# Three gated feed-forward layers of a Trainium2 megakernel: last down product in fp32 with tokens on partitions, and router logits made the same way

## The chip, the cores and the metric

The kernel runs on the 8 cores of one Trainium2 chip. Every core has the same program and its own eighth of the batch (8 sequences of 64 tokens, so N = 512 tokens, in T = 4 tiles of 128). The metric is the device time of the slowest core in microseconds. The engines are called as in the profile: PE (TensorE), PEld (its weight loads), DVE (VectorE), ACT (ScalarE), POOL (GpSimd), SP (the queue that issues transfers).

## What is computed

`x` is `[64, 64, 128]` over the whole chip. Six residual steps follow each other, each on a layer norm of `x`: cross attention, a linear attention block with its own feed-forward layer, a mixture of 16 experts with a shared expert, a second cross attention, a self attention, a mixture of 8 experts with a shared expert. The change touches the three feed-forward parts:

```python
# linear attention block
x = layer_norm(x + attn, g1, b1)
ffn = (silu(x @ Wg + bg) * (x @ Wu + bu)) @ Wd + bd          # hidden width 341
return layer_norm(x + ffn, g2, b2)

# first mixture: 16 experts of width 64, shared expert of width 352
shared = (silu(x @ Sg) * (x @ Su)) @ Sd * sigmoid(x @ shared_gate)
rw, sel = top_k(softmax(x @ gate_w.T), 2); rw = rw / rw.sum()
out = sum over experts e of combine[:, e] * ((silu(x @ Eg[e]) * (x @ Eu[e])) @ Ed[e]) + shared

# second mixture: 8 experts of width 256, shared expert of width 256
vals, idx = top_k(sigmoid(x @ Wg), 2); vals = vals / vals.sum()
out = (shared + routed) / 3
```

## The kernel before

The tokens are kept in two layouts: natural (`x`, `xn`, `x1`: tokens on partitions, 128 features along a row) for norms and residual sums, and turned (features on partitions, 512 tokens along a row) for matrix products.

**fp32 by halves.** A wide product is made from three matmuls with fp32r operands: an operand is split into a high part and the remainder (`Xh`/`Xl`, `gh`/`gl`, `Hh`/`Hl`), and high*high, high*low and low*high are summed in PSUM. ACT makes the high part, DVE (for activations) or POOL (for weights) the low part.

**`GatedFFN`** (three instances, `ffns[0..2]`) walks over blocks of 128 hidden columns: 3 blocks for the linear attention, 11 for the first mixture (3 of the shared expert, which are summed apart, then 8), 18 for the second. For block f, `gates(f)` makes the gate (L980) and the up product (L984), three matmuls of 512 columns each. ACT takes the Silu (L1049, `sg`), DVE multiplies with the up product (L1101; L1103 with biases in the linear attention), and for expert blocks a second time with the routing weight (L1115), which gives `h`. ACT then makes `Hh` (`high`, L1043), DVE `Hl` (`low`, L1090), and PE adds `down(f)` into a PSUM bank, turned (L998 to L1000). The program is written in a pipelined order: `down(f - 2)` follows `gates(f)`. Behind the last block, with `keep_busy` matmuls (L135, which only keep PE at work) between them, come the last two `down`, ACT's copy of the sum to SBUF (L1073, or L1075 with the bias), four transposes on PE (L1032), and DVE's two additions to `x` or `x1` (L1768), one for each half of the tokens.

**After the linear attention's feed-forward** PE makes the keys and values of the second cross attention (L260, L266), waits for the two additions, issues 17 `keep_busy` matmuls, and then the transposes of norm 4 (L229). DVE goes through the norms 3 and 4 meanwhile.

**`Router`.** `tensor_logits` makes the logits turned (18 rows, 512 columns, L829 to L831) once both halves of `Xl` (L1526) are there, ACT copies them to SBUF (L846), PE transposes them (L834), and DVE starts with L875 on the top-2 choice. Its result is turned on PE (L840) and becomes `combT`.

**The splits of the weights** into high and low parts run in the first cross attention between its units (`SPLITS`, `split_high` on ACT, `split_low` on POOL), in the order of `splits`: the linear attention's gate and up weights, its three blocks of down weights, the routers' gates, then the mixtures' parts. `Norm.gpsimd` (L211) is POOL's share of a norm.

The output is written by four transfers that SP issues (L1546), two behind each of the last two additions.

Of the kernel before, what the change touches and what calls it, by code (L numbers as in the profile page):

```python
# [25 lines left out]
P = 128  # L26
# [21 lines left out]
SPLITS = ((1, 4, 1, 1, 1, 2, 1, 0), (1, 1, 1, 1, 1, 1, 0, 0))  # L48
# [71 lines left out]
def f32(ap):  # L120
    return ap.bitcast(F32)
# [24 lines left out]
class Shared:  # L146


    def __init__(self, core):
# [10 lines left out]
        self.logitsT = self.h[0:18, 0, :]  # L160
# [631 lines left out]
class Router:  # L792
# [7 lines left out]
    def __init__(self, core, n, E, gates, combT, X, shared_gate):  # L800
# [9 lines left out]
        if n == 0:  # L810
            core.comb = sb("comb", [P, T, P])
        self.C, self.LT = core.comb, core.shared.logitsT
        self.steps = 8 if shared_gate else 5
        (self.prepared, self.lt_done, self.lt_ready, self.logits_done, self.L_ready, self.step, self.act_step,
         self.best_done, self.marked_done, self.comb_ready, self.c_turned, self.c_hi, self.c_lo) = (
            core.sem(pre + s) for s in ("prepared", "lt_done", "lt_ready", "logits_done", "L_ready", "step", "act_step",
# [10 lines left out]
    def tensor_logits(self, pe, ident):  # L827
        (gh, gl), out = self.gates, self.core.bank67[0:18, 0, :]
        pe.matmul(out, gh, self.X.Xh[:, :], start=True, stop=False)  # L829
        pe.matmul(out, gl, self.X.Xh[:, :], start=False, stop=False)  # L830
        pe.matmul(out, gh, self.X.Xl[:, :], start=False, stop=True).then_inc(self.lt_done, 1)  # L831
        pe.wait_ge(self.lt_ready, 1)
# [10 lines left out]
    def scalar(self, act):  # L843
        E, EX = self.E, self.EX
        act.wait_ge(self.lt_done, 1)
        act.activation(self.LT[:, :], self.core.bank67[0:18, 0, :], ACT.Copy).then_inc(self.lt_ready, 1)  # L846
# [14 lines left out]
    def vector(self, dve):  # L861
# [12 lines left out]
        logits = self.core.bank67[:, 1, 0:18 * T].rearrange("p (t e) -> p t e", t=T)  # L874
# [67 lines left out]
class GatedFFN:  # L942
# [3 lines left out]
    def __init__(self, core, n, f0, w0, blocks, X, combT=None, router=None, out_bias=None, out_scale=1.0, apart=0,  # L946
                 apart_to=None, fillers=(3, 3)):
# [4 lines left out]
        self.router, self.out_bias, self.out_scale = router, out_bias, out_scale  # L952
        self.F = len(blocks)

# [18 lines left out]
    def tensor(self, pe, bank_free, ident):  # L973
# [20 lines left out]
        def down(f):  # L994
            k, r = self.blocks[f], self.blocks[f]["rows"]
            pe.wait_ge(self.h_lo, f0 + f + 1)
# [3 lines left out]
            pe.matmul(out, k["dh"], b["Hl"][0:r, f % 2, :], start=False, stop=f in (self.apart - 1, self.F - 1))\  # L1000
              .then_inc(self.down_done, 1)

# [3 lines left out]
        for f in range(self.F):  # L1006
# [6 lines left out]
            if f >= 2:  # L1013
                down(f - 2)
                if f in self.makers:
                    weights(f)
# [18 lines left out]
    def scalar(self, act, meanwhile={}):  # L1035
# [3 lines left out]
        def high(f):  # L1039
            r = self.blocks[f]["rows"]  # L1040
            act.wait_ge(self.h_ready, f0 + f + 1)
            after(act, self.down_done, f0 + f - 1)
            act.activation(b["Hh"][0:r, f % 2, :], b["h"][0:r, f % 2, :], ACT.Copy).then_inc(self.h_hi, 1)  # L1043

        for f in range(self.F):
# [7 lines left out]
            if f > 0:  # L1053
                high(f - 1)
            if self.apart and f == self.apart + 2:
                act.wait_ge(self.down_done, f0 + self.apart)
# [9 lines left out]
        high(self.F - 1)  # L1066
        if self.apart:
            act.wait_ge(self.apart_added, 1)
        act.wait_ge(self.down_done, f0 + self.F)
        for h in range(2):  # L1070
            at = slice(HALF * h, HALF * h + HALF)
            if self.out_bias is None:
                op = act.activation(b["y"][:, at], c.bank45[:, 1, at], ACT.Copy, scale=self.out_scale)  # L1073
            else:
# [9 lines left out]
    def vector(self, dve):  # L1084
# [8 lines left out]
        for f in range(self.F):  # L1093
# [12 lines left out]
            if f > 0:  # L1106
                low(f - 1)
# [808 lines left out]
```

## Time and profile before

| | us |
|---|---|
| median of 3 runs (lowest, highest) | 222.05 (221.29, 222.1) |
| the profiled execution: its own time | 221.54 |
| the profiled execution: span of the slowest core (all cores) | 219.7 (218.3 to 219.7) |
| PE busy in the span | 197.0 (90%) |
| DVE busy | 148.8 (68%) |
| ACT busy | 117.5 (53%) |
| POOL busy | 80.0 (36%) |

The span runs from the first to the last instruction of a core; the profiled execution's own time is 1.84 us more. All rows below are from core 3, the slowest, in microseconds from the span's start. A matmul record's duration is modelled and includes the way through the array: 512 columns show as about 0.39, while the next one starts 0.23 later. A matmul on plain fp32 operands has two records in the trace; one on fp32r operands and a transpose have one.

### The profile page before, as it was taken

To read this page: it belongs to the slowest core of one execution; us is meant where nothing else is said; L and a number is where in the kernel's file an instruction comes from. 1 tells how busy PE (TensorE), PEld (TensorE's weight loads), DVE (VectorE), ACT (ScalarE), POOL (GpSimd) and SP (SyncE) were. 2 spreads that over 40 slices of the span, in tenths; PEclk is the share of its full clock that TensorE was granted. 3 is DMA by queue.
4 is the path that set the end of the run, shared out by engine and by line. 5 is a ranking of instruction groups with operands and counts; after the bars stand their busy time and mean duration, and the time that the engine had idled before them with its cause. 6 is when DMAs were issued, how large, how long until landed. Compare 5 with 4: busy or idle time off the path is not lost. (4 is left out here: it accounts for less than half of the span.)

```text
span 219.7 us, 4341 instructions; the slowest of 8 cores (218.3 to 219.7 us)
## 1 busy us (share of the span) xinstructions
PE 197.0 (90%) x1617; PEld 125.1 (57%) x1617; DVE 148.8 (68%) x384; ACT 117.5 (53%) x217; POOL 80.0 (36%) x83
## 2 busy tenths in 40 slices
PE   8688999888989988999889999988888899999992
PEld 3465567364646366787334666642453668888851
DVE  1577674757368769978464677487646688878871
ACT  2257878164556165675434787517741755464631
POOL 4496779212402229110069756627902000000000
PEclk9999999999999999999999999999999999999999
DMA  5729856300000000000000240000000000000001
GB/s 115 233 94 259 257 157 159 131 0 3 0 0 0 3 3 0 0 0 0 0 3 0 72 115 37 3 0 0 3 3 0 3 0 1 0 0 0 3 1 48
DMA packets 5301, 9.37 MB, mean 43 GB/s; under 512 B 1184, under 2 KB 2592, under 8 KB 5280
## 3 DMA queue, kind: packets, MB, share of 16 engines
q1 hardware_dynamic: 4992, 9.05, 14.6%
q8 instruction: 13, 0.21, 0.4%
q10 hardware_dynamic: 288, 0.05, 0.1%
q14 instruction: 8, 0.07, 0.1%
HBM read 8.83 MB, written 0.26 MB: 41 GB/s over the span
## 5 line engine op out<-in xcount | busy, mean ns | idle before, releaser
L135 PE MATMUL bank<-busy 128*128 128x512 bf16 x143 | 37.5, 392 | 1.0 <-POOL busy L1551 1.0
L1049 ACT ACTIVATE work_a<-bank 128x512 f32<-128x512 f32 (+1 forms) x29 | 17.2, 598 | 23.4 <-PE bank L980 23.4
L1497 POOL TENSOR_TENSOR moe_l<-raw,moe_h 128x768 fp32r<-128x768 f32 (+1 forms) x15 | 26.3, 1760 | 9.4 <-ACT moe_h L1492 9.3
L211 POOL TENSOR_TENSOR rstd<-ve,power 128x2 f32<-128x2 f32 x16 | 11.2, 709 | 49.5 <-DVE ve L189 49.5
L554 DVE TENSOR_REDUCE mneg<-bank 128x8 bf16<-128x1024 f32 x16 | 19.6, 1224 | 9.7 <-PE bank L394 6.2
L1090 DVE TENSOR_TENSOR work_b<-ffn_h,work_b 128x512 fp32r<-128x512 f32 (+2 forms) x32 | 22.9, 716 | 2.2 <-ACT work_b L1043 2.1
L135 PEld LDWEIGHTS bank<-busy 128*128 128x128 bf16 x143 | 13.7, 103 | 15.5 <-issue 4.3
L1043 ACT ACTIVATE work_b<-ffn_h 128x512 fp32r<-128x512 f32 (+2 forms) x32 | 20.1, 627 | 4.3 <-DVE ffn_h L1115 3.6
L1101 DVE TENSOR_TENSOR work_a<-work_a,bank 128x512 f32<-128x512 f32 x24 | 16.5, 687 | 7.6 <-PE bank L984 7.3
L414 PE MATMUL bank<-spread,K 64*128 64x256 f32 x128 | 21.1, 408 | 0.5 <-DVE K L278 0.5
L325 POOL TENSOR_TENSOR spread<-Q,masks 128x512 f32<-128x512 f32 (+1 forms) x16 | 18.4, 1178 | 3.1 <-DVE spread L325 3.1
L1115 DVE TENSOR_TENSOR ffn_h<-work_a,bank 128x512 f32<-128x512 f32 x24 | 16.3, 680 | 0.0
L998 PE MATMUL bank<-work_b,moe_h 128*128 128x512 f32 (+2 forms) x32 | 13.7, 428 | 2.4 <-DVE work_b L1090 2.1
L980 PE MATMUL bank<-Xh,moe_h 128*128 128x512 f32 (+2 forms) x32 | 13.2, 411 | 0.2 <-ACT work_a L1049 0.2
L984 PE MATMUL bank<-Xh,moe_h 128*128 128x512 f32 (+2 forms) x32 | 12.7, 396 | 0.0
L984 PE MATMUL bank<-Xl,moe_h 128*128 128x512 f32 (+2 forms) x32 | 12.7, 396 | 0.0
L980 PE MATMUL bank<-Xl,moe_h 128*128 128x512 f32 (+2 forms) x32 | 12.6, 395 | 0.0
L980 PE MATMUL bank<-Xh,moe_l 128*128 128x512 f32 (+2 forms) x32 | 12.6, 395 | 0.0
L984 PE MATMUL bank<-Xh,moe_l 128*128 128x512 f32 (+2 forms) x32 | 12.6, 395 | 0.0
L1000 PE MATMUL bank<-work_b,moe_h 128*128 128x512 f32 (+2 forms) x32 | 12.6, 393 | 0.0
L999 PE MATMUL bank<-work_b,moe_l 128*128 128x512 f32 (+2 forms) x32 | 12.6, 392 | 0.0
L518 ACT ACTIVATE work_a<-bank,mask_bias 128x1024 f32<-128x1024 f32 x8 | 8.9, 1114 | 6.8 <-PE bank L424 6.8
(195 smaller groups left out, 397.9 us busy)
## 6 DMA issues: line engine op xcount, KB each, us to landing
raw<-in_moe_g SPq DMA_DIRECT2D x4, 384.0 KB, 3.9
raw<-in_moe_u SPq DMA_DIRECT2D x4, 384.0 KB, 4.0
raw<-in_moe_d SPq DMA_DIRECT2D x4, 384.0 KB, 3.2
xattn_W<-in_xattn_W SPq DMA_DIRECT2D x2, 320.0 KB, 7.0
rows<-in_rows SPq DMA_DIRECT2D x1, 640.0 KB, 7.9
la_w<-in_la_w SPq DMA_DIRECT2D x1, 533.0 KB, 4.2
ctxT<-in_ctxT SPq DMA_DIRECT2D x2, 256.0 KB, 7.1
raw<-in_moe_g SPq DMA_DIRECT2D x1, 320.0 KB, 6.6
```

What stands on the lines that cost most here:

```text
L135: pe.matmul(bank, self.busy[:, :], cols(self.busy[:, :], 1, 4), start=True, stop=True)
L325: eng.tensor_tensor(to, q.unsqueeze(len(q.shape) - 1).broadcast_to(to.shape), mask.unsqueeze(len(q.shape)).broadcast_to(to.shape), ALU.mult)\
L414: op = pe.matmul(self.score_banks(u)[:, v, at:at + HALF], self.kv.K[head_rows(v), u * SK:u * SK + SK], q[:, at:at + HALF], start=half == 0 ...
L554: dve.tensor_reduce(b["mneg"][:, u % 2, :].rearrange("p (a g) -> p a g", a=2)[:, :, 0:PAIRS // 2], c.bank01[:, :, :].rearrange("p a (g k) ...
L980: op = pe.matmul(c.bank01[0:r, f % 2, :], w, xs[:, :], start=start, stop=xs is X.Xl)
L984: op = pe.matmul(c.bank23[0:r, f % 2, :], w, xs[:, :], start=start, stop=xs is X.Xl)
L1043: act.activation(b["Hh"][0:r, f % 2, :], b["h"][0:r, f % 2, :], ACT.Copy).then_inc(self.h_hi, 1)
L1049: act.activation(b["sg"][0:r, f % 2, :], c.bank01[0:r, f % 2, :], ACT.Silu, bias=0.0 if k["bg"] is None else k["bg"]).then_inc(self.sg_rea ...
L1090: dve.tensor_tensor(b["Hl"][0:r, f % 2, :], b["h"][0:r, f % 2, :], f32(b["Hh"][0:r, f % 2, :]), ALU.subtract).then_inc(self.h_lo, 1)
L1101: op = dve.tensor_tensor(to, b["sg"][0:r, i, :], c.bank23[0:r, i, :], ALU.mult)
L1115: dve.tensor_tensor(b["h"][0:r, i, :], b["hm"][0:r, i, :], c.bank45[0:r, 0, :], ALU.mult)\
L1497: pool.tensor_tensor(lo, w, f32(hi), ALU.subtract).then_inc(lo_done, 1)
```

## The change

- The last block of each mixture is no longer split into halves and no longer summed in the turned bank. `natural(f, t)` multiplies `h` itself (fp32, 128 tokens of tile t as the stationary operand) with the fp32 down weights (128 columns), straight into the natural layout, in the banks that the block before the last has left free.
- The turned sum of the other blocks is copied by ACT as before, but then is multiplied by the identity and added on top of `natural` in the same PSUM tiles. The factor 1/3 of the second mixture moves from ACT's copy to DVE's addition.
- In the linear attention all three blocks are natural: no `high`, `low`, ACT copy or transposes are left. Its bias `bd` is spread by one matmul and one ACT copy to `down_bias`, and added to `b1_all` on POOL. Three splits of down weights go.
- `tensor_logits` takes the tokens as the stationary operand, 12 matmuls of 18 columns; two tiles wait for each half of `Xl`. The ACT copy and the 4 transposes go.
- PE's second key matmul now waits for the two additions; the 17 `keep_busy` matmuls stay behind the values. In the first mixture the last block's weight matmul comes ahead of `down(8)`. `keep_busy` matmuls at the ends: from 3 and 3 to 2 in the mixtures, from 1 and 0 to 0 in the linear attention; ahead of norm 2, 12 become 11.

```diff
-SPLITS = ((1, 4, 1, 1, 1, 2, 1, 0), (1, 1, 1, 1, 1, 1, 0, 0))
+SPLITS = ((1, 1, 1, 1, 1, 2, 1, 0), (1, 1, 1, 1, 1, 1, 0, 0))
...
+    def tensor_logits(self, pe):
+        (gh, gl), X = self.gates, self.X
         for t in range(T):
-            op = pe.transpose(self.core.bank67[:, 1, 18 * t:18 * t + 18], self.LT[:, P * t:P * t + P], ident[0:18, 0:18])
+            if t % 2 == 0:
+                pe.wait_ge(X.ready, X.count(t // 2))
+            at = slice(P * t, P * t + P)
+            for tokens, gates in ((X.Xh, gh), (X.Xh, gl), (X.Xl, gh)):
+                first = t == 0 and gates is gh and tokens is X.Xh
+                op = pe.matmul(self.core.bank67[:, 0, 18 * t:18 * t + 18], tokens[:, at], gates, start=first,
+                               stop=tokens is X.Xl, skip_group_check=True)
         op.then_inc(self.logits_done, 1)
...
+        def natural(f, t):
+            pe.wait_ge(self.h_ready, f0 + f + 1)
+            r, h = self.blocks[f]["rows"], self.h_of(f)
+            return pe.matmul(self.natural_tile(t), h[:, P * t:P * t + P], self.blocks[f]["d"],
+                             start=f == self.halved and t % 2 == 0, stop=False, skip_group_check=True)
...
         pe.wait_ge(self.sg_ready, f0 + self.F - 1)
-        for f, fillers in zip((self.F - 2, self.F - 1), self.fillers):
-            c.keep_busy(pe, c.bank01[:, self.F % 2, :], fillers)
-            down(f)
-        if self.apart:
-            pe.wait_ge(self.apart_scaled, T)
+        pe.wait_ge(self.hm_ready, f0 + self.F - 1)
+        c.keep_busy(pe, self.natural_bank(0), self.fillers)
+        if self.halved:
+            down(self.halved - 1)
+        if self.natural_ready is not None:
+            self.natural_ready(pe)
+        for f in range(self.halved, self.F - 1):
+            for t in range(T):
+                natural(f, t)
         for h in range(2):
-            pe.wait_ge(self.y_ready, 2 * self.n + h + 1)
-            for i in range(2):
-                at = HALF * h + P * i
-                op = pe.transpose(c.bank67[:, h, P * i:P * i + P], b["y"][:, at:at + P], ident[:, :])
+            for t in (2 * h, 2 * h + 1):
+                op = natural(self.F - 1, t)
+            if self.halved:
+                pe.wait_ge(self.y_ready, 2 * (self.n - 1) + h + 1)
+                for t in (2 * h, 2 * h + 1):
+                    op = pe.matmul(self.natural_tile(t), b["y"][:, P * t:P * t + P], ident[:, :], start=False, stop=True,
+                                   skip_group_check=True)
             op.then_inc(self.turned, 1)
...
-            if f > 0:
+            if 0 < f <= self.halved:
                 high(f - 1)
...
+                pool.wait_ge(down_bias_ready, 1)
+                pool.tensor_tensor(b1_all, b1_all, down_bias[:, :], ALU.add).then_inc(x1_scaled, 1)
...
-                for k in range(NCK):
-                    kv[1].tensor_keys(pe, k)
+                kv[1].tensor_keys(pe, 0)
+                pe.wait_ge(ffn_added, 2)
+                kv[1].tensor_keys(pe, 1)
                 for k in range(NCK):
                     kv[1].tensor_values(pe, k)
-                pe.wait_ge(ffn_added, 2)
                 core.keep_busy(pe, core.bank67[:, 0, :], 17)
```

PE's instructions behind the last `gates` of the second mixture (`work_b` is `Hh` and `Hl`, `OT` the turned sum, `raw` the unsplit down weights). Before:

```order
L135 MATMUL bank<-busy 128x512 x2
L998 MATMUL bank<-work_b,moe_h 128x512 [waits ffn_h_lo]
L999 MATMUL bank<-work_b,moe_l 128x512
L1000 MATMUL bank<-work_b,moe_h 128x512
L135 MATMUL bank<-busy 128x512 x3
L998 MATMUL bank<-work_b,moe_h 128x512 [waits ffn_h_lo]
L999 MATMUL bank<-work_b,moe_l 128x512
L1000 MATMUL bank<-work_b,moe_h 128x512
L1032 MATMUL bank<-ident,OT 128x128 [waits ffn_y_ready]
```

And now:

```order
L1001 MATMUL bank<-work_b,moe_h 128x512 [waits ffn_h_lo]
L1002 MATMUL bank<-work_b,moe_l 128x512
L1003 MATMUL bank<-work_b,moe_h 128x512
L1010 MATMUL bank<-raw,ffn_h 128x128 [waits ffn_h_ready,in_raw2]
L1010 MATMUL bank<-raw,ffn_h 128x128 [waits ffn_h_ready]
L1051 MATMUL bank<-ident,OT 128x128 [waits ffn_y_ready]
L1051 MATMUL bank<-ident,OT 128x128
L1010 MATMUL bank<-raw,ffn_h 128x128 [waits ffn_h_ready] x2
L1051 MATMUL bank<-ident,OT 128x128 [waits ffn_y_ready]
L1051 MATMUL bank<-ident,OT 128x128
```

The last block's product no longer waits for its low half (`ffn_h_lo`), only for `h`, and the sum that ACT copies is complete one block earlier.

PE from the end of the linear attention's gates to the first mixture, before (first fence) and now (second fence; `la_d` holds the unsplit down weights, `work_a` the third block's `h`):

```order
L1000 MATMUL bank<-work_b,moe_h 128x512
L1032 MATMUL bank<-ident,OT 128x128 [waits ffn_y_ready]
L1032 MATMUL bank<-ident,OT 128x128
L260 MATMUL bank<-ctxT,xattn_W 128x512 [waits in_mask]
L260 MATMUL bank<-ctxT,xattn_W 128x512
L266 MATMUL bank<-xattn_W,ctxT 128x128 x8
L135 MATMUL bank<-busy 128x512 [waits ffn_added]
L135 MATMUL bank<-busy 128x512 x16
L229 MATMUL bank<-ident,xn 128x128 [waits normed] x4
```

```order
L1010 MATMUL bank<-la_d,ffn_h 128x128 [waits ffn_h_ready,ffn_hm_ready,ffn_sg_ready]
L1010 MATMUL bank<-la_d,ffn_h 128x128 [waits ffn_h_ready] x7
L1010 MATMUL bank<-la_d,work_a 128x128 [waits ffn_h_ready] x4
L259 MATMUL bank<-ctxT,xattn_W 128x512 [waits in_mask]
L259 MATMUL bank<-ctxT,xattn_W 128x512 [waits ffn_added]
L265 MATMUL bank<-xattn_W,ctxT 128x128 x8
L135 MATMUL bank<-busy 128x512 x17
L228 MATMUL bank<-ident,xn 128x128 [waits normed] x4
```

The wait for the additions (`ffn_added`) has moved ahead of the second key matmul and of all value matmuls; in exchange twelve matmuls stand where there were nine of 512 columns and four transposes.

## Rows read from the trace of the kernel before

**Rows 1.** Windows: busy time of each engine (count), granted clock (PEclk), DMA share.

```profile
177.00:211.00 34.00, 34.00 (x146) 27.26 (x146) 29.28 (x47) 17.78 (x31) 0.00 (x0) 1.00 0.00 1
211.00:219.70 8.70, 4.25 (x18) 1.80 (x16) 3.10 (x6) 1.33 (x4) 0.00 (x0) 0.95 0.10 30
```

**Rows 2.** Timeline, end of the second mixture: start, us, engine, line, tiles [idle before].

```profile
211.89 0.68 DVE L1115 TENSOR_TENSOR ffn_h<-work_a,bank 128x512 f32<-128x512 f32 x1
212.02 0.50 PE L998 MATMUL bank<-work_b,moe_h 128*128 128x512 f32 x1
...
212.59 0.39 PE L1000 MATMUL bank<-work_b,moe_h 128*128 128x512 f32 x1
...
213.26 0.69 DVE L1090 TENSOR_TENSOR work_b<-ffn_h,work_b 128x512 fp32r<-128x512 f32 x1 [0.70 <-ACT work_b L1043]
...
214.58 0.40 PE L1000 MATMUL bank<-work_b,moe_h 128*128 128x512 f32 x1
215.01 0.66 ACT L1073 ACTIVATE OT<-bank 128x256 f32<-128x256 f32 x2 [1.78 <-PE bank L1000]
...
215.45 0.71 PE L1032 MATMUL bank<-ident,OT 128*128 128x128 f32 x4 [0.47 <-ACT OT L1073]
215.92 0.93 DVE L1768 TENSOR_TENSOR x<-x,bank 128x256 f32<-128x256 f32 x2 [1.97 <-PE bank L1032]
216.37 1.76 SPq L1546 DMA_DIRECT2D out<-x  x4
```

**Rows 3.** Timeline, PE: fp32 matmuls of 128 columns and what follows; one weight load.

```profile
68.61 1.95 PE L266 MATMUL bank<-xattn_W,ctxT 128*128 128x128 f32 x16
70.39 3.83 PE L135 MATMUL bank<-busy 128*128 128x512 bf16 x17
...
212.02 0.19 PEld L998 LDWEIGHTS bank<-work_b,moe_h 128*128 128x128 f32 x1 [0.57 <-DVE work_b L1090]
```

**Rows 4.** Timeline, linear attention's feed-forward end to the first mixture's router.

```profile
61.73 0.39 PE L984 MATMUL bank<-Xl,moe_h 128*85 128x512 f32 x1
...
66.89 1.88 PE L260 MATMUL bank<-ctxT,xattn_W 128*128 128x512 f32 x4
...
74.06 1.23 PE L229 MATMUL bank<-ident,xn 128*128 128x128 f32 x4
...
62.33 0.75 DVE L1103 SCALAR_TENSOR_TENSOR ffn_h<-bank,columns,work_a 85x512 f32<-85x512 f32 x1
...
66.82 0.42 DVE L1768 TENSOR_TENSOR x<-x,bank 128x256 f32<-128x256 f32 x1 [2.16 <-PE bank L1032]
...
67.76 0.39 DVE L1768 TENSOR_TENSOR x<-x,bank 128x256 f32<-128x256 f32 x1
...
75.74 0.42 DVE L1526 TENSOR_TENSOR Xl<-bank,Xh 128x256 fp32r<-128x256 f32 x1 [0.25 <-ACT Xh L1520]
76.08 1.28 DVE L298 TENSOR_TENSOR V<-bank,rows 128x512 f32<-128x512 f32 x2
78.29 0.23 DVE L875 COPY route_L<-bank 128x68 f32<-128x68 f32 x1 [0.93 <-PE bank L834]
...
79.91 1.28 ACT L1049 ACT_TABLE_LOAD   x1
```

**Rows 5.** Timeline, end of the first mixture.

```profile
104.58 0.68 DVE L1115 TENSOR_TENSOR ffn_h<-work_a,bank 128x512 f32<-128x512 f32 x1
...
108.83 0.42 DVE L1768 TENSOR_TENSOR x<-x,bank 128x256 f32<-128x256 f32 x1 [2.18 <-PE bank L1032]
...
105.28 0.39 PE L1000 MATMUL bank<-work_b,moe_h 128*128 128x512 f32 x1
```

**Rows 6.** Timeline, ahead of the second mixture's router.

```profile
168.20 1.24 PE L135 MATMUL bank<-busy 128*128 128x512 bf16 x5
...
168.82 0.42 DVE L1526 TENSOR_TENSOR Xl<-bank,Xh 128x256 fp32r<-128x256 f32 x1 [0.50 <-ACT Xh L1520]
...
171.39 0.19 DVE L875 COPY route_L<-bank 128x32 f32<-128x32 f32 x1 [2.14 <-PE bank L834]
```

More of the change, by code:

```diff
@@ L1012, in tensor @@
                         weights(m)
-            if f >= 2:
+            last = f == self.F - 1
+            if last and f in self.makers:
+                weights(f)
+            if 2 <= f < self.halved + 2:
                 down(f - 2)
-                if f in self.makers:
+                if f in self.makers and not last:
                     weights(f)
@@ L1065, in scalar @@
                 meanwhile[f]()
-        high(self.F - 1)
+        if self.halved == 0:
+            return
         if self.apart:
             act.wait_ge(self.apart_added, 1)
-        act.wait_ge(self.down_done, f0 + self.F)
+        act.wait_ge(self.down_done, self.d0 + self.halved)
         for h in range(2):
             at = slice(HALF * h, HALF * h + HALF)
-            if self.out_bias is None:
-                op = act.activation(b["y"][:, at], c.bank45[:, 1, at], ACT.Copy, scale=self.out_scale)
-            else:
-                op = act.activation(b["y"][:, at], c.bank45[:, 1, at], ACT.Identity, bias=self.out_bias)
-            op.then_inc(self.y_ready, 1)
+            act.activation(b["y"][:, at], c.bank45[:, 1, at], ACT.Copy).then_inc(self.y_ready, 1)
     def gpsimd_apart(self, pool):
@@ L1097, in vector @@
             dve.wait_ge(self.u_done, f0 + f + 1)
-            after(dve, self.h_lo, f0 + f - 1)
-            to = b["h"][0:r, i, :] if plain else b["hm"][0:r, i, :]
+            if self.halved:
+                after(dve, self.h_lo, self.d0 + f - 1)
+            to = self.h_of(f) if plain else b["hm"][0:r, i, :]
             if k["bu"] is None:
@@ L1116, in vector, with natural_half @@
                    .then_inc(self.h_ready, 1)
-        low(self.F - 1)
-    def natural(self, h):
-        return self.core.bank67[:, h, 0:HALF].rearrange("p (t d) -> p t d", d=D)
+    def natural_half(self, h):
+        return self.natural_bank(h)[:, 0:HALF].rearrange("p (t d) -> p t d", d=D)
 class SelfAttention:
@@ L1660, in _ @@
                 core.keep_busy(pe, core.bank01[:, 0, :], 4)
-                for h in range(2):
-                    pe.wait_ge(halves[1].ready, halves[1].count(h))
-                routers[0].tensor_logits(pe, ident)
+                routers[0].tensor_logits(pe)
                 def first_mixture(eng):
@@ L1694, in _ @@
                 core.keep_busy(pe, core.bank01[:, 0, :], 5)
-                for h in range(2):
-                    pe.wait_ge(halves[2].ready, halves[2].count(h))
-                routers[1].tensor_logits(pe, ident)
+                routers[1].tensor_logits(pe)
                 ffns[2].tensor(pe, lambda eng: eng.wait_ge(lo_done, n_moe1), ident)
@@ L1767, in wait @@
                             dve.wait_ge(ffns[n].turned, 2 * n + h + 1)
-                            dve.tensor_tensor(to[:, at, :], plus[:, at, :], ffns[n].natural(h), ALU.add)\
-                               .then_inc(ffn_added, 1)
+                            if ffns[n].out_scale == 1.0:
+                                op = dve.tensor_tensor(to[:, at, :], plus[:, at, :], ffns[n].natural_half(h), ALU.add)
+                            else:
+                                op = dve.scalar_tensor_tensor(out=to[:, at, :], in0=ffns[n].natural_half(h),
+                                                              scalar=ffns[n].out_scale, in1=plus[:, at, :],
+                                                              op0=ALU.mult, op1=ALU.add)
+                            op.then_inc(ffn_added, 1)
                         dve.wait_ge(ffn_added, 2 * n + t // 2 + 1)
```

80 lines of the change are left out of this document (47 added, 33 removed).

## The prediction

> **What bounds the kernel now.** I read the granted clock first, by windows. In the dense part of the second mixture PE is busy for all of 34.00 us with 146 matmuls at a granted clock of 1.00, so 0.233 us for each, and no other engine is full; only in the last stretch does the clock stand at 0.95, with PE at work for 4.25 of 8.70 us [rows 1]. Nothing in the change takes matmuls out of the dense parts. What is to be gained lies in the joints: the ends of the three feed-forward layers and the two router starts, where one short instruction waits for another. So I read these five places in the timeline, asking at each which instruction the next stage really waits for.
>
> The end of the second mixture shows the chain [rows 2]. The last `h` starts on DVE at 211.89 and takes 0.68. Then ACT's high part, DVE's low part (213.26, 0.69), three `down` matmuls (the last starts at 214.58), ACT's copy (215.01), transposes (215.45), DVE's additions (215.92, two in 0.93), and SP's four transfers from 216.37, 1.76 for four, 0.44 each. From `h` ready (212.57) to the first addition there are 3.35 us with hardly any work in them. The first mixture has the same shape: `h` ready at 105.26, first addition at 108.83 [rows 5]. In the linear attention the last up matmul starts at 61.73 and the first addition at 66.82 [rows 4].
>
> **Prices.** A plain fp32 matmul of 128 columns has two records; 16 such records lie between 68.61 and 70.39 [rows 3], so 0.111 us a record and 0.22 a matmul. The tokens are the stationary operand there, as in the change, so the row is a precedent for `natural` and for the product with the identity. A weight load that nothing hides costs 0.11: the L998 matmul that starts from a wait shows 0.50, L1000 in the dense order 0.39 [rows 2]. From the start of a 512-column matmul to the start of its reader it takes 0.43 (214.58 to 215.01 [rows 2]); 0.16 of that is the longer stream, so I take 0.3 for 128 columns.
>
> **1. End of the linear attention.** Removed: nine matmuls of 512 columns, three ACT halves, three DVE lows, the ACT copy and four transposes. PE is free of gates at 61.97 (61.73 + 0.23 [rows 4]). Eight `natural` of blocks 0 and 1 take 8 x 0.22 = 1.8, to 63.75. The third `h` (0.75, at 62.33 behind a DVE low that is gone now [rows 4]) is ready at 63.0, so it hides under them. Two more `natural` to 64.2, with their last record starting at 64.1, and the first addition comes at 64.5 instead of 66.82: **2.3** (bounds 1.9, if two loads are open, and 2.5). POOL's extra addition to `b1_all` and ACT's 128-column copy stand in front of waits that end later, and cost nothing; if that cover were gone they would cost under 0.5 each.
>
> What is late next: PE now waits for both additions before the second key matmul. The second addition started at 67.76 and took 0.39 [rows 4], now about 65.45 to 65.85. PE reaches it at 64.65 + 0.86 (half of the key product's 66.89 to 68.61 [rows 3, 4]) = 65.5, waits 0.35, then keys 0.86 and values 1.78 to 68.6, and 17 `keep_busy` (70.39 to 74.06 [rows 3, 4], 3.67) to 72.3. Norm 4's transposes come 1.8 earlier than 74.06, not 2.3. Only its first half suffers, as the second waits for DVE anyway; I carry a loss of 0.1 into `Xl`.
>
> **2. First router.** `Xl` ended at 76.16, DVE's values (1.28) at 77.36, the router began at 78.29 [rows 4]. Now 12 matmuls stream 18 columns; the price is the load, 12 x 0.11 = 1.3. In the new frame: `keep_busy` ends at 73.55, logits at 74.9, plus 0.3 = 75.2. DVE's values end at 77.36 - 2.2 = 75.15. The two meet: gain beyond the joint before **0.8** (bounds below). What the DVE chain sets behind it follows: ACT's table load at 79.91 [rows 4] sits behind the router's exponentials, and the first Silu behind the load, so the whole mixture moves with it, 3.1 in all.
>
> By the Trainium skill, TensorE: Matmul & The Clock Gate, section LDWEIGHTS (loading the stationary operand), a load takes the number of stationary columns over 1.2 GHz, 107 ns for 128; the trace agrees with its 0.11. The same page, in the section The mechanism of part 3, says that a weight load overlaps running matmuls only where row groups differ, which speaks against this change, since all these loads use all rows; the trace does not bear it out at 0.111 us a record, and the time by it is that of rival C.
>
> **3. End of the first mixture.** `down(9)` begins at 104.7 as before, since its low part does (its last matmul at 105.28 [rows 5]). The last `h` is ready at 105.26, PE at 105.53; two `natural` to 106.0. ACT copies the sum of the other blocks from 105.28 + 0.43 = 105.7, 0.39 for the first half, to 106.1. The product with the identity: open load 0.11, three more records 0.33, plus 0.3 = 106.9 for the first addition, against 108.83: **1.9** (1.5 to 2.1). The second addition stays 0.94 behind on DVE, as in rows 4. The weight matmul that now stands ahead of `down(8)` was not waited for. POOL's extra copy of the last down block replaces three longer splits in the first attention, where PE sets the pace: zero.
>
> **4. Second router.** No value product hides the end here. `Xl` ends at 169.24, the five `keep_busy` issued from 168.20 at 0.22 each end at 169.3, DVE began at 171.39 [rows 6]. Now 169.3 + 1.3 + 0.3 = 170.9: **0.5** (up to 0.7).
>
> **5. End of the second mixture.** `down(16)` starts at 212.02 [rows 2], PE is free at 212.83, two `natural` to 213.3. ACT copies from 212.59 + 0.43 = 213.0 to 213.4. Identity product from 213.45: first addition 213.45 + 0.11 + 0.33 + 0.3 = 214.2. Then eight more records: the last starts at 214.8, second addition at 215.1. DVE's addition now has a scalar; the row with PSUM and scalar shows 0.75 where a plain one shows 0.68 for 512 columns [rows 2, 4], so 0.5 for 256. SP's third transfer can go at 215.6 instead of 216.37 + 0.88 = 217.25: **1.6** (1.2 to 1.8).
>
> **Sum.** 2.3 + 0.8 + 1.9 + 0.5 + 1.6 = 7.1 against the profiled execution's 221.54: 214.4. The three runs' mean is 0.3 above it and their median 0.5; I put the forecast at **214.7**.
>
> **Rivals.**
> **B, the logits take no less time.** For it: the load's own record is 0.19 [rows 3], and behind an 18-column stream nothing else can hide it. 12 x 0.19 = 2.3 instead of 1.3 costs 1.0 at each router (terms -0.2 and -0.5): 216.7 on the same footing. Against: open loads cost 0.11. Chance 0.14.
> **C, load and stream add up in the fp32 matmuls.** An open load of 0.11 before each stream of 0.11 makes 0.22 a record: 20 records take the first term to 0.1, the third to 1.3, the last to 0.2; sum 2.9, 218.9. Rows 3 speak against it. Chance 0.03.
> **D, PE's order takes back part of the first joint.** The keys, values and 17 `keep_busy` now start only behind the additions; if PE came out of them 0.8 later than worked out, norm 4 would hang on it with both halves, and so would all that follows: 215.5. Chance 0.09.
> **E, slower: the granted clock falls.** Ten `keep_busy` are gone, and the joints hold short matmuls in place of 512-column ones. Its place would be the dense second mixture: at 1.2 GHz 512 columns take 0.43, 0.20 more than now. From 41 matmuls on (8.2 us, the gain and 0.5% more) the kernel is slower; half of the 146 in rows 1 would give 229. Against: the clock is 1.00 now in spite of longer waits than will be left, and 0.95 only where PE has half its time free. Chance 0.03.
>
> **Numbers.** My case 0.70; 0.01 is left for the change doing nothing at all. With all lower bounds the gain is 1.9 - 0.2 + 1.5 - 0.5 + 1.2 = 3.9, with all upper ones 2.5 + 1.0 + 2.1 + 0.7 + 1.8 = 8.1: 213.4 to 217.6 from the sum, and 213.3 to 217.8 with the 0.3 of the runs partly on it. That holds my case, B and D. Within 0.5% (about 1.1 us, what a measurement of this kernel can tell from no change) lie a part of C and the last case, 0.03; slower 0.03; faster 0.94.
>
> **What would show it.** Right: first additions at about 64.5, 103.8 (106.9 less the 3.1 from before it) and 208.7 (214.2 less 3.1, 1.9 and 0.5); 24 records of `natural` in the linear attention at 0.111; DVE idle for less than 0.2 ahead of the first router; logits in about 1.3. B shows as 0.19 between logit matmuls, C as 0.22 between fp32 records, D as norm 4's transposes directly behind a `keep_busy` with `xn` long ready, E as PEclk under 1.0 in the mixtures. The forecast is wrong if the dense parts get longer than 34.0 us, or if DVE or ACT wait at a joint for something not named here.

## The result, and the profile after

The change runs in 229.68 us (median of four, 229.25 to 229.87), the kernel before beside it in 221.67 (221.29 to 222.1). It is slower, where 214.7 was forecast: by the executions that count as fast, two of the change's four, the ratio is 1.035 (95% interval 1.0325 to 1.0381), but as all four of the change have cores at a lowered clock, that is no comparison at equal clock. The cores of the profiled execution, with span and mean granted clock:

```profile
span 227.5 us, 4384 instructions; the slowest of 8 cores (211.3 to 227.5 us)
...
PEclk9999999999988888888888888888888888888888
...
core 0: 226.8 us, clock 0.867
core 1: 227.3 us, clock 0.868
core 2: 213.4 us, clock 1.000
core 3: 211.3 us, clock 1.000
core 4: 227.5 us, clock 0.866
core 5: 227.4 us, clock 0.867
core 6: 211.6 us, clock 1.000
core 7: 211.6 us, clock 1.000
```

Two groups of cores with nothing between them: 2, 3, 6 and 7 at full clock need 211.3 to 213.4 us, where all eight needed 218.3 to 219.7 before; cores 0, 1, 4 and 5 have lost a part of their clock and need 226.8 to 227.5. The time is that of the slowest core. Windows of core 1 (columns as in [rows 1]) show when and by how much:

```profile
62.50:63.00 0.50, 0.50 (x7) 0.50 (x6) 0.00 (x0) 0.49 (x2) 0.00 (x0) 0.98 0.00 0
63.00:63.50 0.50, 0.50 (x6) 0.50 (x5) 0.00 (x0) 0.12 (x1) 0.00 (x0) 0.81 0.00 0
...
177.00:211.00 34.00, 33.64 (x130) 27.52 (x130) 26.72 (x59) 16.48 (x29) 0.00 (x0) 0.81 0.00 1
...
220.00:225.00 5.00, 4.22 (x23) 2.89 (x21) 2.47 (x5) 0.67 (x3) 0.00 (x0) 0.88 0.04 11
```

The clock is 1.00 up to 62.5 us and 0.81 from 63, and it stays there for some 160 us, joints and attention included; only inside the 220 to 225 slice, near 223, does it come back. What PE does as it falls, in the timeline of the same core, is the linear attention's new down products:

```profile
61.41 2.01 PE L1010 MATMUL bank<-la_d,ffn_h 128*128 128x128 f32 x16
63.24 1.25 PE L1010 MATMUL bank<-la_d,work_a 85*128 85x128 f32 x8
64.31 1.97 PE L259 MATMUL bank<-ctxT,xattn_W 128*128 128x512 f32 x3
```

Twenty-four fp32 records directly behind the dense gates, with PE and its weight loads full. In the dense second mixture consecutive matmuls of this core then start 0.26 apart, where core 3 has 0.23:

```profile
180.23 0.43 PE L983 MATMUL bank<-Xl,moe_h 128*128 128x512 f32 x1
180.49 0.43 PE L987 MATMUL bank<-Xh,moe_h 128*128 128x512 f32 x1
```

From the end of these products (the L259 row) core 1 takes 227.3 - 64.3 = 163.0 us to its end; core 3, whose L259 starts at 63.46, takes 147.8. So a drop costs 15.2 us, twice what the change was to gain.

**The forecast's terms on a core at full clock.** Core 3 after, against core 3 before, whose rows are rows 2 to 6 (timelines):

```profile
56.52 0.47 PE L983 MATMUL bank<-Xh,moe_h 128*128 128x512 f32 x1
...
60.78 1.95 PE L1010 MATMUL bank<-la_d,ffn_h 128*128 128x128 f32 x16
...
62.57 1.06 PE L1010 MATMUL bank<-la_d,work_a 85*128 85x128 f32 x8
63.31 0.42 DVE L1813 TENSOR_TENSOR x<-x,bank 128x256 f32<-128x256 f32 x1 [1.52 <-PE bank L1010]
...
71.95 0.76 DVE L1564 TENSOR_TENSOR Xl<-bank,Xh 128x256 fp32r<-128x256 f32 x2 [0.87 <-ACT Xh L1558]
72.42 0.28 PE L835 MATMUL bank<-gates_h,Xh 128*128 128x18 f32 x1
...
73.67 0.26 PE L835 MATMUL bank<-gates_h,Xl 128*128 128x18 f32 x1
73.97 0.23 DVE L875 COPY route_L<-bank 128x68 f32<-128x68 f32 x1
...
100.25 0.68 DVE L1145 TENSOR_TENSOR ffn_h<-work_a,bank 128x512 f32<-128x512 f32 x1
...
102.73 0.42 DVE L1813 TENSOR_TENSOR x<-x,bank 128x256 f32<-128x256 f32 x1 [1.80 <-PE bank L1051]
...
162.71 0.42 DVE L1564 TENSOR_TENSOR Xl<-bank,Xh 128x256 fp32r<-128x256 f32 x1 [0.50 <-ACT Xh L1558]
...
164.62 0.19 DVE L875 COPY route_L<-bank 128x32 f32<-128x32 f32 x1 [1.48 <-PE bank L835]
...
205.11 0.68 DVE L1145 TENSOR_TENSOR ffn_h<-work_a,bank 128x512 f32<-128x512 f32 x1
...
207.43 0.42 DVE L1815 SCALAR_TENSOR_TENSOR x<-bank,x 128x256 f32<-128x256 f32 x1 [1.65 <-PE bank L1051]
...
207.89 1.80 SPq L1584 DMA_DIRECT2D out<-x  x4
```

The first gate matmul started at 57.71 in core 3 before:

```profile
57.71 0.47 PE L980 MATMUL bank<-Xh,moe_h 128*128 128x512 f32 x1
```

That core had 1.19 us less behind it when the change began to act, but this is spread between cores and no gain: over all eight, the first gate starts at 57.08 on average in both traces (56.3 to 57.7 before, 56.5 to 58.6 after). Stretch by stretch:

| stretch | before | after | gained | forecast |
|---|---|---|---|---|
| first gate to first addition | 9.11 | 6.79 | 2.3 | 2.3 |
| to the first router's copy (L875) | 11.47 | 10.66 | 0.8 | 0.8 |
| to the last `h` of mixture 1 | 26.97 | 26.96 | 0.0 | 0 |
| to the first addition (mixture 1's end) | 3.57 | 1.80 | 1.8 | 1.9 |
| to the last `Xl` (its start) | 59.99 | 59.98 | 0.0 | 0 |
| to the second router's copy | 2.57 | 1.91 | 0.7 | 0.5 |
| to the last `h` of mixture 2 | 41.18 | 41.17 | 0.0 | 0 |
| to the last output DMA's issue end | 5.56 | 3.90 | 1.7 | 1.6 |

The sum is 7.25, against 7.1 forecast, and 219.7 - 1.19 - 7.25 is core 3's 211.3. The four cores at full clock need 212.0 on average, the eight before 219.1: 7.1 apart.

### The profile page after: what moved, and what is told of

Its sections match the earlier page's. It is cut to its first block and busy times, and to the rows that moved or that the text cites. A ratio compares the mean times of both kernels' runs of the same rounds, so it can differ in the third digit from the quotient of the medians.

```text
span 227.5 us, 4384 instructions; the slowest of 8 cores (211.3 to 227.5 us)
## 1 busy us (share of the span) xinstructions
PE 214.2 (94%) x1648; PEld 144.6 (64%) x1648; DVE 145.7 (64%) x379; ACT 111.2 (49%) x206; POOL 79.6 (35%) x82
## 5 line engine op out<-in xcount | busy, mean ns | idle before, releaser
L135 PE MATMUL bank<-busy 128*128 128x512 bf16 x133 | 39.5, 435 | 1.0 <-POOL busy L1589 1.0
L413 PE MATMUL bank<-spread,K 64*128 64x256 f32 x128 | 22.8, 438 | 0.5 <-DVE K L277 0.5
L1119 DVE TENSOR_TENSOR work_b<-ffn_h,work_b 128x512 fp32r<-128x512 f32 (+1 forms) x27 | 19.2, 709 | 0.5 <-ACT work_b L1075 0.5
L1075 ACT ACTIVATE work_b<-ffn_h 128x512 fp32r<-128x512 f32 (+1 forms) x27 | 16.9, 624 | 0.0
L983 PE MATMUL bank<-Xh,moe_h 128*128 128x512 f32 (+2 forms) x32 | 14.3, 447 | 0.0
L983 PE MATMUL bank<-Xh,moe_l 128*128 128x512 f32 (+2 forms) x32 | 13.8, 430 | 0.0
L983 PE MATMUL bank<-Xl,moe_h 128*128 128x512 f32 (+2 forms) x32 | 13.8, 430 | 0.0
L987 PE MATMUL bank<-Xl,moe_h 128*128 128x512 f32 (+2 forms) x32 | 13.7, 429 | 0.0
L987 PE MATMUL bank<-Xh,moe_h 128*128 128x512 f32 (+2 forms) x32 | 13.7, 429 | 0.0
L987 PE MATMUL bank<-Xh,moe_l 128*128 128x512 f32 (+2 forms) x32 | 13.7, 429 | 0.0
L413 PEld LDWEIGHTS bank<-spread,K 64*128 64x128 f32 x128 | 11.6, 201 | 2.3 <-issue 0.9
L1001 PE MATMUL bank<-work_b,moe_h 128*128 128x512 f32 (+1 forms) x27 | 12.2, 451 | 0.9 <-DVE work_b L1119 0.8
L1528 ACT ACTIVATE moe_h<-raw 128x768 fp32r<-128x768 f32 (+1 forms) x15 | 12.1, 815 | 0.0
```

Of the source, the lines that this page charges most:

```text
L135: pe.matmul(bank, self.busy[:, :], cols(self.busy[:, :], 1, 4), start=True, stop=True)
L413: op = pe.matmul(self.score_banks(u)[:, v, at:at + HALF], self.kv.K[head_rows(v), u * SK:u * SK + SK], q[:, at:at + HALF], start=half == 0 ...
L983: op = pe.matmul(c.bank01[0:r, f % 2, :], w, xs[:, :], start=start, stop=xs is X.Xl)
L987: op = pe.matmul(c.bank23[0:r, f % 2, :], w, xs[:, :], start=start, stop=xs is X.Xl)
L1001: pe.matmul(out, k["dh"], b["Hh"][0:r, f % 2, :], start=f in (0, self.apart), stop=False)
L1119: dve.tensor_tensor(b["Hl"][0:r, f % 2, :], b["h"][0:r, f % 2, :], f32(b["Hh"][0:r, f % 2, :]), ALU.subtract).then_inc(self.h_lo, 1)
```

## The experiments

The experiments ran on three chips, B, C and D. A stands for the chip of the result, whose number was not kept, so it may be one of them. The first thing that they showed is that the kernel before drops as well. A drop takes a pair of cores (0/1, 2/3, 4/5 or 6/7) to a mean clock of about 0.87 (0.82 to 0.85 for some pairs of the four longest executions, 235.2 to 240.7 us); "2 of 5" below counts executions with a dropped pair, "3/20" the pairs. One pair is enough to make an execution long, so a median says little and the counts say most. In no execution did one core of a pair drop alone. Executions of one kernel share a chip, so only rows of the same letter are compared where it can be helped.

| kernel | executions | pairs | median us |
|---|---|---|---|
| before, chip A (of the result; counted by its times) | 0 of 4 | 0/16 | 221.67 |
| change, chip A | 4 of 4 | 12/16 | 229.68 |
| before, beside the next four, B | 7 of 7 | 9/28 | 234.46 |
| change without its linear attention part, B | 4 of 6 | 6/24 | 230.13 |
| the linear attention part alone, B | 4 of 5 | 9/20 | 233.82 |
| change with a pause, B | 2 of 5 | 3/20 | 216.04 |
| change with zero down weights, B | 1 of 4 | 1/16 | 214.44 |
| before, beside the next four, B | 11 of 14 | 17/56 | 234.48 |
| before again, B | 6 of 12 | 10/48 | 228.41 |
| change again, B | 7 of 7 | 13/28 | 229.58 |
| change without nine `keep_busy`, B | 6 of 6 | 9/24 | 230.45 |
| change with a pause again, B | 2 of 5 | 2/20 | 215.69 |
| before, beside the next three, C | 10 of 11 | 14/44 | 235.07 |
| before with cuts in the first attention, C | 0 of 6 | 0/24 | 223.81 |
| change with the cuts, C | 6 of 6 | 22/24 | 231.86 |
| change with cuts and pause, C | 0 of 6 | 0/24 | 218.71 |
| before, beside the next four, D | 5 of 7 | 7/28 | 234.32 |
| change with cuts and zero down weights, D | 0 of 5 | 0/20 | 217.94 |
| change with cuts, linear attention as before, D | 0 of 4 | 0/16 | 218.16 |
| cuts, linear attention part of the change alone, D | 6 of 6 | 13/24 | 235.98 |
| change with cuts and 0.9 us of bf16 matmuls, D | 3 of 6 | 4/24 | 225.75 |

**The parts.** `e1_la_as_before` is the change with the linear attention's feed-forward, its splits, bias and key order as before; `e2_la_alone` has only that part of the change. A switch for each part chooses the code of before or after:

```diff
-LA_NATURAL, MIX_NATURAL, TOKEN_LOGITS = True, True, True
+LA_NATURAL, MIX_NATURAL, TOKEN_LOGITS = False, True, True
```

> The change with the linear attention's feed-forward, its splits, its bias and the order of the keys as before; both mixtures' ends and both routers' logits as changed. Theory A (the fp32 natural products of the linear attention, issued right behind its dense gates, bring the granted clock from 1.00 to 0.81): all cores at 0.99 to 1.00 to the end, and the joints gain 0.9 at the first router, 1.9, 0.5 and 1.6, so 216.5 to 217.5. Rival B (the logit products or the mixtures' ends also bring it down, or would if the first had not): mean clock about 0.88 or less on most cores, above 225.

> The kernel before with only the linear attention's feed-forward changed (twelve fp32 natural products, bias through down_bias, second key product behind the additions). Theory A: the clock falls to 0.81 near 62 us on most cores and stays there, mean 0.87, 232 to 235 (the change's 229.7 plus the 4 to 5 us of the other joints). Rival B: clock 1.00 and about 219, 2.3 less than before.

`e1` dropped in 4 of 6 without the new products, so on this chip they are not the only cause. In its trace core 2 (clock 0.867) falls elsewhere:

```profile
10.00:15.00 5.00, 4.28 (x32) 3.04 (x33) 3.64 (x6) 3.18 (x6) 4.95 (x7) 0.94 0.15 33
15.00:20.00 5.00, 4.50 (x68) 2.98 (x63) 3.88 (x6) 2.42 (x4) 3.76 (x4) 0.81 1.01 279
...
170.00:175.00 5.00, 4.19 (x94) 2.69 (x95) 1.88 (x8) 2.23 (x5) 0.00 (x0) 0.85 0.01 3
175.00:180.00 5.00, 4.04 (x22) 1.90 (x20) 3.89 (x19) 0.77 (x2) 1.38 (x2) 1.00 0.00 0
```

It falls at some 13.5 us and is back at some 174: again 160 us. This is in code whose matmuls the change leaves alone, and it mixes both kernels' numbers here. `e2` does not settle the cause. Its one execution without a drop took 222.29, as core 7 reached its first gate 3 us later than the others and needed 220.3; the other seven needed 216.2 to 217.7, which is the linear attention's 2.3 less than before.

**A pause, and zeros.** `e3_pause` makes PE wait for the third `h` before its first natural product, which parts the products from the gates. `e4_zero_down` gives the same products a tile of zeros in place of `la_d`, so the linear attention's feed-forward adds only its bias there.

```diff
+        if self.halved == 0:
+            pe.wait_ge(self.h_ready, f0 + self.F)
         for f in range(self.halved, self.F - 1):
             for t in range(T):
                 natural(f, t)
```

```diff
...
-d=la_d[0:r, i, :],
+d=zero_down[0:r, :],
```

> The change with one more wait: ahead of the first natural product of the linear attention PE waits for the third block's h, which leaves it idle for about 0.9 us between the gates and the twelve products. Theory A1 (an unbroken run of gates and fp32 products does it): clock 1.00, about 214.5 to 215.5 (the change's full-clock cores plus 0.8). Theory A2 (the burst of fp32 products itself, whatever stands ahead of it): 0.81 from about 63 us again, 229 to 231.

> The change with a tile of zeros in place of the linear attention's down weights in the twelve natural products (so its feed-forward adds only its bias); every instruction and its order is the same. Theory A3 (what PE draws by the data that it multiplies brings the clock down): clock 1.00 at 62 us, 213 to 215. Theory A4 (the number and kind of instructions does it, not their data): 0.81 from about 62 us, 229 to 230.

Both drop less often, 3/20 and 1/16 pairs against the change's 13/28 on this chip (`e5` below). Neither is free of it; as the early place is still there, this was to be expected, but no trace of theirs shows a drop, and so where it fell. With zeros, all of the change's instructions run undropped in 214.16 to 214.48 us: the sum gave 214.4. The three executions of the two kernels that did drop took 228.9 to 230.6.

**The change and the kernel before side by side; the `keep_busy` ahead.** A rival of mine was that the length of PE's unbroken work decides: nine bf16 `keep_busy` stand ahead of the gates. `e7_no_fill` leaves them out, `e5` and `e6` are the two kernels unedited, `e8` is `e3` once more.

```diff
-                core.keep_busy(pe, core.bank45[:, 0, :], 9)
```

> The change as it is, once more, beside the kernel before. Theory A (the linear attention's fp32 burst brings the clock down, starting near 62.7 us as on four cores of its first profile): most pairs of cores at a mean clock of 0.87 in most runs, over 226, and more of them than of the kernel before on the same chip; cores that keep 1.00 have spans of 211 to 213.5. Rival L (the drop comes by luck of the chip and the moment, as it did to the kernel before): as large a share of dropped pairs as the kernel before beside it (it had 9 of 28 beside the first experiments).

> The kernel before, as an experiment of its own, to have a trace of it on this chip. Where a pair of cores drops: if its drop starts near 13.5 us (as in the profile of the change with the old linear attention) the kernels share a trigger in the first attention that the change does not touch; if it starts at 58 to 70 us, the linear attention's feed-forward triggers it with the old products too. Spans 218.3 to 219.8 at clock 1.00, 232 to 233.5 where it dropped.

> The change without the nine keep_busy matmuls ahead of the linear attention's gates, so PE rests for some 2 us there and the unbroken run from the fillers through gates and fp32 products is 2 us shorter. Theory A1 (the length of the unbroken run counts): few dropped pairs, under 1 in 4. Theory A2 (the fp32 burst as such): as many as the change. Span at clock 1.00 within 0.3 of the change's if nothing else moves.

> The change with PE's wait for the third block's h ahead of the twelve natural products, again (3 of 20 pairs dropped the last time, 12 of 16 in the change's first runs, on another chip). Theory A1 (the unbroken run): under 1 in 4 pairs dropped and clearly fewer than the change beside it. Rival L (luck of the chip): the same share as the change. At clock 1.00 spans of 212.5 to 214, 0.8 above the change's.

The change dropped 13 of 28 pairs and the kernel before beside it 17 of 56 (27 of 104 with `e6`), which does not tell the two apart. `e6` was to show where the kernel before falls, but its profiled execution kept its clock, so no trace shows a fall of the kernel before. The 6 of 6 of `e7` say little by themselves, as the early place is still in it; its trace says more. Core 4 has PE idle for 1.87 us before its first gate, and still drops behind the products, which start at 61.78 (windows), so work ahead of the gates is not needed for a fall:

```profile
56.00:57.00 1.00, 0.00 (x0) 0.00 (x0) 0.48 (x2) 0.84 (x2) 0.00 (x0) 1.00 0.00 0
...
63.00:64.00 1.00, 1.00 (x11) 1.00 (x10) 0.00 (x0) 0.48 (x2) 0.00 (x0) 0.95 0.00 0
64.00:65.00 1.00, 1.00 (x7) 0.83 (x7) 0.59 (x2) 0.00 (x0) 0.00 (x0) 0.81 0.00 0
```

Cores 0 and 1 of this same execution fall at 13.5 us, cores 4 and 5 near 64: two places, each on its own pair. In `e5` cores 0 and 1 fall at the early place (windows of core 0, then PE's timeline there):

```profile
14.50:15.00 0.50, 0.23 (x1) 0.10 (x1) 0.50 (x2) 0.00 (x0) 0.50 (x1) 1.00 0.31 26
15.00:15.50 0.50, 0.18 (x2) 0.21 (x4) 0.50 (x3) 0.00 (x0) 0.50 (x2) 0.85 0.75 102
```

```profile
10.15 1.88 PE L259 MATMUL bank<-ctxT,xattn_W 128*128 128x512 f32 x4
11.86 1.05 PE L265 MATMUL bank<-xattn_W,ctxT 128*128 128x128 f32 x8
12.85 0.40 PE L388 MATMUL bank<-K,Q 64*128 64x128 bf16 x8
13.18 1.16 PE L265 MATMUL bank<-xattn_W,ctxT 128*128 128x128 f32 x8
```

So the early place, too, is a run of plain fp32 matmuls without a gap, with only eight short bf16 products (0.3 us) in it: the first attention's keys and values. Executions without a drop alone, `e8` has 0.974 of the time of the kernel before (0.971 to 0.9767), where the forecast for the change without the pause was 0.967.

**Each place taken out.** Eight bf16 `keep_busy` cut the first attention's run into pieces (two behind each key product, two halfway through the first values, two ahead of the second). `e9` is the kernel before with them, `e10` the change, `e11` the change with cuts and pause.

```diff
                 kv[0].tensor_keys(pe, 0)
+                core.keep_busy(pe, core.bank01[:, 0, :], 2)
                 loaded(pe, "ctx1")
                 kv[0].tensor_keys(pe, 1)
+                core.keep_busy(pe, core.bank01[:, 0, :], 2)
-                kv[0].tensor_values(pe, 0)
+                kv[0].tensor_values(pe, 0, lambda: core.keep_busy(pe, core.bank01[:, 0, :], 2))
...
-                att[0].tensor(pe, first_attention, lambda: kv[0].tensor_values(pe, 1),
-                              proj[0])
+
+                def second_values():
+                    core.keep_busy(pe, core.bank45[:, 1, :], 2)
+                    kv[0].tensor_values(pe, 1)
+                att[0].tensor(pe, first_attention, second_values, proj[0])
```

> The kernel before with eight more keep_busy matmuls (bf16, all ones) cut into the first attention's run of plain fp32 products: two behind each key product, two in the middle of the first values, two ahead of the second. Theory A (an unbroken run of plain fp32 products starts the drop, here at 13.5 us): fewer executions with a dropped pair than of the kernel before beside it (24 of 33 so far on this chip), at most 1 in 4; at clock 1.00 some 1.7 more, 223. Rival P (the start of dense work as such, whatever its kind): as many as before.

> The change with the same eight keep_busy matmuls in the first attention. Theory A says that only the linear attention's burst is left: drops begin near 64.5 us (62.7 + 1.7) in the profile if there is one, on a share of pairs like that on the first chip (12 of 16) or somewhat less, and none at 13 to 15 us. Rival L (the change adds no trigger of its own): as few drops as the broken kernel before.

> The change with the eight keep_busy matmuls in the first attention and the pause ahead of the linear attention's natural products. Theory A: hardly any drop, all runs at 216.5 to 217.7 (the paused version's 215.6 and 1.7 for the fillers), below the kernel before's undisturbed 221.5. Rival P: 4 of 10 executions or more with a dropped pair at 230 to 232, as the pause alone left.

This is the cleanest result of the study. With the cuts the kernel before goes from 10 of 11 to 0 of 6, so on this chip the early place is what slowed it. The change with the same cuts drops in 22 of 24 pairs, and in its trace cores 2 to 5 all fall near 65 us, so its products are a second place. With the pause as well, which is the only difference between `e10` and `e11`, 0 of 24. Core 3 of `e10` and of `e11` (windows), and `e11`'s PE around its pause (this view ends at 66 us, in the middle of the products):

```profile
60.00:65.00 5.00, 5.00 (x34) 4.21 (x33) 2.25 (x3) 3.13 (x5) 1.26 (x1) 1.00 0.00 0
65.00:70.00 5.00, 4.97 (x27) 3.37 (x26) 4.46 (x21) 1.37 (x2) 1.51 (x2) 0.84 0.00 0
```

```profile
60.00:65.00 5.00, 4.05 (x18) 2.75 (x16) 2.25 (x3) 2.95 (x4) 2.21 (x2) 1.00 0.00 0
65.00:70.00 5.00, 4.57 (x28) 3.46 (x29) 2.07 (x11) 1.28 (x3) 0.07 (x1) 1.00 0.00 0
```

```profile
63.66 0.39 PE L1007 MATMUL bank<-Xl,moe_h 128*85 128x512 f32 x1
65.22 1.02 PE L1030 MATMUL bank<-la_d,ffn_h 128*128 128x128 f32 x7 [1.17 <-DVEq L1183]
```

A gap of 1.17 us decides over 13 us. `e11` is a version of the whole change that dropped in none of 6: 218.71 us (217.55 to 220.15), 5.1 under `e9` and 3.2 under the one execution of the kernel before that kept its clock on this chip (221.87). The cuts themselves cost 1.9 (`e9` against that same execution). The pause without them takes 215.6 when no pair drops, which was so in 6 of 10 executions.

**What of the change does it, and does data matter.** All four have the cuts. `e12` adds the zeros of `e4` (the linear attention's feed-forward again adds only its bias), `e13` has the linear attention as before, `e14` only the linear attention's part; `e15` puts two `keep_busy` ahead of each of the first two groups of four products, without a pause.

```diff
         for f in range(self.halved, self.F - 1):
+            if self.halved == 0:
+                c.keep_busy(pe, c.bank45[:, 0, :], 2)
```

> The change with the first attention's fillers (which alone dropped in 6 of 6 executions, 22 of 24 pairs) and zeros in place of the linear attention's down weights, so its feed-forward adds only its bias. Theory A3 (the draw, which depends on data): hardly any pair drops, about 216.2. Theory A4 (the kind and order of instructions): as before, 231 to 233.

> The change with the linear attention's part as before and the first attention's fillers; mixtures' ends and logits as changed. Theory A (the linear attention's fp32 run is the second trigger): no pair drops, spans near 216, 217.5 to 218.5 in all. Rival B (the logit products or the mixtures' ends drop the clock too): pairs at 0.87 to 0.95 by where it starts, over 222.

> The kernel before with the linear attention's part changed and the first attention's fillers. Theory A: most pairs drop from about 65 us on, 235 to 237 (the change's 232 and 4 to 5 for the joints that stay old). Rival B: no drop, 221 to 221.5.

> The change with the first attention's fillers and, in place of a pause, two keep_busy matmuls (bf16, all ones) ahead of each of the first two groups of four natural products, 0.9 us of PE. Theory A1 (any stretch of low draw in the run will do): few or no drops, about 217.5. Rival A5 (PE must be idle, or the groups of four are enough by themselves): most pairs drop, 232.

`e13` and `e14` divide the change: both mixtures' ends and the logits drop none of 16 pairs, the linear attention's part alone drops 13 of 24. `e13` takes 218.16 us (217.45 to 219.62), on another chip than `e11`'s 218.71: leaving the linear attention as it was costs no more than the pause that its new products need. Two cores of `e14`'s trace, one of each kind:

```profile
core 3: 217.7 us, clock 0.998
core 4: 233.4 us, clock 0.866
```

`e14`'s cores at full clock (217.7 to 220.6 us, their middle 218.8) stand 2.4 under those of `e9` (220.9 to 222.0, middle 221.2): the linear attention's 2.3. `e12` shows that timing is not all. PE issues the same records in the same place and at the same rate,

```profile
63.60 1.95 PE L1030 MATMUL bank<-zero_down,ffn_h 128*128 128x128 f32 x16
```

and with zeros streaming against the same `h` none of 20 pairs drops, where 13 of 24 did with weights on this chip (`e14`; 22 of 24 in `e10`, on chip C). What the products compute on decides as well. `e15` has 4 of 24 pairs, fewer than both but not none; the change with cuts alone was not run on chip D, so how much its matmuls help is not shown. They do less than the pause: bf16 matmuls over constant data relieve less than PE standing still, or 0.4 us at a time is too short; these two were not told apart.

## Why the prediction was wrong

**Steps 1 to 5** came out on core 3, which kept its clock. Each term is within 0.2 us of the table above, most within 0.1. Shifted by the 1.19 us that core 3 was ahead, the first additions lie at 64.5, 103.9 and 208.6, forecast 64.5, 103.8 and 208.7. The logits took 12 x 0.11, and the 24 natural records 0.11 each. The pieces between the joints did not change by more than 0.01.

**Rival B** is out: logit matmuls start 0.11 apart, the 0.19 of the load's own record does not add. **Rival C** is out too: 0.11 a record with full-row loads, and the last term, 0.2 by it, came out at 1.7. **Rival D** did not come: PE waited 0.21 for the second addition (0.35 worked out), and the last `Xl` ended at 72.71, or 73.90 when shifted, 2.26 ahead of before, where 2.2 was worked out.

**The step that failed** is the one that was not written as a step: the sum was made at a granted clock of 1.00 in every stretch, and the fall of the clock, rival E, was priced for another place and given 0.03. The sum holds on four cores of eight of the profiled execution, and the time is that of the slowest. In its place the runs showed a clock of 0.81 for 160 us. A drop costs 15.2 us, the sum gains 7.2: 221.7 + 15.2 - 7.2 = 229.7, which is the measured median.

**Rival E** had the right subject at 0.03, and nothing else right. It put the fall in the dense second mixture; it came near 63 us, in the linear attention. It took the level to be 1.2 GHz; it was 0.81 of full speed. It gave as the reason that PE would have too little to do; the fall came where PE and its loads were fuller than before, and the trace of `e7` shows that idle time ahead of the gates does not keep it off. Its 229 matched by luck. What misled me was [rows 1]: full PE for 34 us at 1.00 seemed to say that no amount of work lowers the clock. But those are fp32r matmuls of 512 columns. The change put plain fp32 products with a load every 0.11 us behind the gates, and no stretch of the kernel before had this combination at this place. The nearest precedent, the keys and values of [rows 3], had been read for its price alone; its sister in the first attention is where three changed kernels fell in their traces (`e1`, `e5`, `e7`), and the place that `e9` had to cut for the kernel before to stop dropping on chip C. For chips B and D that it is the same place is likely, but not shown.

By the Trainium skill, TensorE: Matmul & The Clock Gate, Seeing it yourself, a peak-current limit takes a die to 13/16 of 2.4 GHz (1.95 GHz) when three of its cores run dense matmuls, holds it while the load lasts, and spares zeroed inputs. The traces agree with the level (0.81), and the runs with the zeros (0 of 20 pairs). They differ in the rest: here pairs of cores fell, one or more at a time, and not always a whole die, dense fp32r matmuls on all eight cores did not bring it on (34 us at 1.00), and the clock stayed down for 160 us through attention and joints that had run at 1.00 before.

**What stays open.** The kernel before dropped in none of 4 executions on chip A and in 39 of 51 on chips B, C and D; why that differs was not found. On chip B the kernel before dropped in 24 of 33 executions, the versions with pause or zeros in 5 of 14, though the early place is in all of them; why it acts less often in the changed kernel, whose splits beside it are other ones, was not looked into. How short the pause can be, and how many fp32 records in a row are safe, was not tried. That current is what the limit looks at is argued from the zeros and the page; nothing here measured it.

## What to carry to other kernels

A change that replaces a few long matmuls by many short plain fp32 ones directly behind dense work is not priced by its instructions alone: compare the granted clock of every core, and of several executions, before believing a sum. If pairs of cores fall, find the first window under 1.00 on each, read what PE does in the microseconds before it, and part that run by a wait that PE can afford; here 1.2 us of idle PE bought back 13. And if two kernels are compared in a few executions only, one of them may owe its lead to luck that the next executions reverse: on chip B, where both had dropped pairs, the change's 229.6 beat the 234.5 of before.

## What was unexpected in the hardware

- A fall to 0.81 lasted 160 to 162 us in all 20 cores that show one in a trace (by windows of 0.5 us), wherever it began: 13.5 to 174 us in `e1`, 63 to 223 in the change, 65 to 226 in `e10`.
- It took pairs of neighbouring cores in all 84 dropped executions of the table. Where it began is known from six traces; one of them (`e7`) holds both kinds.
- In the 14 cores that fell behind the linear attention's products it came 1.3 to 2.8 us after the first of them. In the first attention it came at 13.4 us in `e1`, within the fp32 run, and in `e5` at 15 us, when PE was already at half load.
- With the nine `keep_busy` gone, core 2 of `e7` shows another, shorter fall, to a mean of 0.76 over 55 to 60 us. PE had been idle for 1.88 us, ran its first gates at 1.00, and then stood at 0.50 (1.2 GHz) for some 4 us, with matmuls of 512 columns 0.43 apart. Cores 3, 6 and 7 show a like one of 4 us, and the four have spans of 212.9 to 214.1 us, against the 211.3 to 213.4 of the change's cores at full clock. This is the level, and the idle PE ahead of it, that rival E had in mind; it cost far less than the fall to 0.81:

```profile
55.00:60.00 5.00, 3.36 (x10) 2.73 (x11) 1.60 (x3) 1.66 (x4) 2.57 (x2) 0.76 0.00 0
```
